# Reordering TensorE's work within the steps of a selective-scan stage

## The edit

TensorE's order within a step is changed. The contraction of a tile (16 products) is done in two halves at the beginning of the first and second step of the next tile; the transposes and one half of the direct term come at the beginning of the third step, the projection and the other half at the beginning of the fourth. After that piece comes the norm's product, where there is one, and the drive of two steps ahead last. VectorE gates a tile one step earlier, and ScalarE's two copies move to the third and fourth step of the same tile. The counts of the semaphores follow.

```diff
--- before.py
+++ after.py
@@ -924,13 +924,13 @@
             return min(t // STEPS + 1, NC)
 
         def norm_at(t):
-            return t // STEPS + max(t - 3, 0) // 4 + max(t - 6, 0) // 4
+            return t // STEPS + max(t - 2, 0) // 4 + max(t - 3, 0) // 4
 
         def turn_at(j):
-            return 2 * j + norms_until(4 * j + 6)
+            return 2 * j + norms_until(4 * j + 5)
 
         def project_at(j):
-            return 2 * j + 1 + norms_until(4 * j + 9)
+            return 2 * j + 1 + norms_until(4 * j + 6)
 
         block = ctx.enter_context(nc.Block())
 
@@ -1043,44 +1043,47 @@
                     mm = pe.matmul(N[:, DI:DI + D], yT[:, c], out_w[:, c], start=(c == 0), stop=(c == 1))
                 mm.then_inc(n_ps.sem, 1)
 
-            def direct(j):
-                if j:
+            def direct(j, c):
+                if j and c == 0:
                     pe.wait_ge(yg_ok.sem, yg_ok.at(j - 1))
-                for c in range(2):
-                    pe.matmul(Y[:, 0:DI], xc[:, j % RING, c], d_diag[:, c], start=(c == 0), stop=False,
-                              skip_group_check=True)
-
-            def contract(j):
+                pe.matmul(Y[:, 0:DI], xc[:, j % RING, c], d_diag[:, c], start=(c == 0), stop=False,
+                          skip_group_check=True)
+
+            def contract(j, half):
                 s = j % RING
-                pe.wait_ge(v_ok.sem, v_ok.at(4 * j + 3, 4))
-                if norms_until(4 * j + 3):
+                if half == 0:
+                    pe.wait_ge(v_ok.sem, v_ok.at(4 * j + 3, 4))
                     pe.wait_ge(c_ok.sem, c_ok.at(norms_until(4 * j + 3) - 1))
-                for n in range(4):
+                for n in (2 * half, 2 * half + 1):
                     for q in range(4):
                         mm = pe.matmul(Y[q * B:(q + 1) * B, 0:DI], cd[:, s, q, n * B:(n + 1) * B],
                                        h[:, (4 * j + q) % HR, n * DI:(n + 1) * DI], start=False, stop=(n == 3),
                                        skip_group_check=True)
-                mm.then_inc(y_ok.sem, 1)
+                if half:
+                    mm.then_inc(y_ok.sem, 1)
 
             drive(0)
             drive(1)
             for t in range(L):
                 j = t // 4
+                if t % 4 == 0 and j:
+                    contract(j - 1, 0)
+                if t % 4 == 1 and j:
+                    contract(j - 1, 1)
+                if t % 4 == 2:
+                    if j:
+                        turn(j - 1)
+                    direct(j, 0)
+                if t % 4 == 3:
+                    if j:
+                        project(j - 1)
+                    direct(j, 1)
+                if t % STEPS == 0:
+                    norm(t)
                 if t + 2 < L:
                     drive(t + 2)
-                if t % STEPS == 0:
-                    norm(t)
-                if t == 0:
-                    direct(0)
-                if t % 4 == 0 and j:
-                    contract(j - 1)
-                if t % 4 == 1 and j > 1:
-                    project(j - 2)
-                if t % 4 == 2 and j:
-                    direct(j)
-                    turn(j - 1)
-            contract(NTILE - 1)
-            project(NTILE - 2)
+            contract(NTILE - 1, 0)
+            contract(NTILE - 1, 1)
             turn(NTILE - 1)
             project(NTILE - 1)
 
@@ -1138,17 +1141,16 @@
                 if t + 1 < L:
                     decay_exp(t + 1, 0)
                     decay_exp(t + 1, 1)
-                if t % 4 == 2 and j > 1:
-                    projected(j - 2)
+                if t % 4 == 2 and j:
+                    turned(j - 1)
+                if t % 4 == 3 and j:
+                    projected(j - 1)
                 if t % STEPS == 0:
                     norm(t)
                 if t + 2 < L:
                     decay_tanh(t + 2)
                 if t % STEPS == 0:
                     scale_c(t)
-                if t % 4 == 3 and j:
-                    turned(j - 1)
-            projected(NTILE - 2)
             turned(NTILE - 1)
             projected(NTILE - 1)
 
@@ -1196,7 +1198,7 @@
                 decayed(t, 1)
                 driven(t, 0)
                 driven(t, 1)
-                if t % 4 == 2 and t > 4:
+                if t % 4 == 1 and t > 4:
                     gated(t // 4 - 1)
             gated(NTILE - 1)
```

## The program it belongs to

```python
def step(h, inp):
    dA_t, dB_t, x_t, C_t, t = inp
    h = h * dA_t + dB_t * x_t[:, :, None]
    nrm = jnp.sqrt(jnp.sum(h * h, axis=(1, 2), keepdims=True))
    fac = jnp.minimum(20.0 / (nrm + 1e-08), 1.0)
    h = jnp.where(t % 10 == 0, h * fac, h)
    y = jnp.einsum('bdn,bn->bd', h, C_t) + D_param * x_t
    return (h, y)
...
x_out = x_ssm * (gate * jax.nn.sigmoid(gate)) @ W_out.T
```

## Baseline

| | value |
|---|---|
| median of 3 runs | 1850.32 us (1845.96 to 1851.58) |
| profiled execution, its time and its span | 1846.92 us, 1845.1 us |
| busy over the span | PE 1522.8 us, VectorE 1463.3 us, ScalarE 1173.9 us, GpSimd 1093.5 us |
| additions `h = a + U` (460 recorded) | first at 703.1 us, last at 1444.4 us |
| busy in 1090 to 1140 us, in the scan | PE 44.74, VectorE 45.23, ScalarE 41.23, GpSimd 42.18 of 50 us |
| mean granted clock of TensorE there | 0.86 |

### Profiler output for the unedited kernel

The page is one execution under the profiler, slowest core; times in us unless marked ns, Lnnn a source line. Parts: engine busy times, 40 slices in busy tenths (PEclk is TensorE's granted clock), DMA queues, the critical chain, the costliest instruction groups (busy, mean ns, idle before and its releaser), DMA issues. The chain is left out here.

```text
span 1845.1 us, 33311 instructions
## 1 busy us (share of the span) xinstructions
PE 1522.8 (83%) x10392; PEld 916.8 (50%) x10392; DVE 1463.3 (79%) x2711; ACT 1173.9 (64%) x1916; POOL 1093.5 (59%) x724
## 2 busy tenths in 40 slices
PE   4998899998888877888888888888888477787866
PEld 2444444444444434555555555555555266665652
DVE  4788888787888756888889888888889378788757
ACT  3556555555556537888788887888888355555534
POOL 3555555555555537878878787787878433333300
PEclk8999989999999996888788887888878698989978
DMA  4555555666555578555565555555555312121002
GB/s 133 158 172 155 171 155 169 177 186 194 181 154 164 153 227 170 137 138 145 139 152 137 136 146 141 149 137 143 144 143 132 111 50 68 45 60 54 2 1 91
DMA packets 275110, 245.50 MB, mean 133 GB/s; under 512 B 22832, under 2 KB 245040, under 8 KB 274992
## 3 DMA queue, kind: packets, MB, share of 16 engines
q1 hardware_dynamic: 274992, 244.05, 48.3%
HBM read 159.56 MB, written 84.41 MB: 132 GB/s over the span
## 5 line engine op out<-in xcount | busy, mean ns | idle before, releaser
L991 POOL TENSOR_TENSOR s_z<-s_a,s_dtb 128x1024 f32<-128x1024 f32 x256 | 596.3, 2364 | 8.4 <-DMA s_dtb<-dt 8.4
L1016 PE MATMUL s_U<-s_dtx,s_bd 32*128 32x256 f32 x2048 | 334.1, 449 | 103.5 <-DVE s_h L1182 71.4
L328 POOL TENSOR_TENSOR m_hid<-m_hb,m_cb 128x512 f32<-128x512 f32 x128 | 201.6, 1575 | 277.9 <-DVE m_hb L681 277.9
L1167 DVE TENSOR_TENSOR s_a<-s_h,s_dA 128x512 f32<-128x512 f32 x512 | 326.8, 679 | 34.0 <-ACT s_dA L1106 33.2
L1016 PEld LDWEIGHTS s_U<-s_dtx,s_bd 32*128 32x128 f32 x2048 | 198.9, 207 | 209.9 <-DVE s_h L1182 121.3
L1106 ACT ACTIVATE s_dA<-s_z 128x512 f32<-128x512 f32 x512 | 286.3, 592 | 11.9 <-DVE s_a L1167 6.1
L1182 DVE TENSOR_TENSOR s_h<-s_a,s_U 128x512 f32<-128x512 f32 x460 | 293.3, 677 | 0.0
L1098 ACT ACTIVATE s_z<-s_z 128x1024 f32<-128x1024 f32 x256 | 267.0, 1043 | 5.2 <-POOL s_z L991 5.2
L550 ACT ACTIVATE m_sl<-m_gu 128x512 f32<-128x512 f32 x144 | 85.7, 595 | 226.0 <-PE m_gu L386 225.7
L1060 PE MATMUL s_Y<-s_h,s_cd 128*32 128x256 f32 x2048 | 187.0, 529 | 0.2 <-DVE s_h L1182 0.2
L385 PE MATMUL m_gu<-m_xnT,m_gate_w 128*128 128x512 f32 x288 | 160.2, 640 | 0.0
(11 more groups left out here) (180 smaller groups left out, 2728.5 us busy)
## 6 DMA issues: line engine op xcount, KB each, us to landing
m_cb<-cs SPq DMA_DIRECT2D x64, 512.0 KB, 8.4
bcd<-m_bcd SPq DMA_DIRECT2D x32, 1024.0 KB, 12.0
s_dtb<-dt SPq DMA_DIRECT2D x256, 128.0 KB, 2.9
s_dtx<-dtx SPq DMA_DIRECT2D x128, 128.0 KB, 3.0
s_bd<-bcd SPq DMA_DIRECT2D x128, 128.0 KB, 3.1
s_cd<-bcd SPq DMA_DIRECT2D x256, 64.0 KB, 2.9
G<-m_G SPq DMA_DIRECT2D x16, 512.0 KB, 3.0
xc<-m_xc SPq DMA_DIRECT2D x16, 512.0 KB, 11.7
```

Of the source, the lines that this page charges most:

```text
L328: pool.tensor_tensor(hid[:, s], hb[:, s], cb[:, p, j], ALU.mult).then_inc(hid_ok.sem, 1)
L991: pool.tensor_tensor(z[:, t % ZR].rearrange("p (n d) -> p n d", n=4), a16[:], dtb[:, j % RING, t % 4].unsqueeze(1).broadcast_to([P, 4, DI] ...
L1016: mm = pe.matmul(U[:, t % 2, n // 2, n % 2 * DI:(n % 2 + 1) * DI], bd[r, s, q, n % 2 * P:(n % 2 + 1) * P], dtx[r, s, q], start=True, stop= ...
L1167: v.tensor_tensor(a[:, at], h[:, (t - 1) % HR, at], dA[:, at], ALU.mult).then_inc(v_ok.sem, 1)
```

## A guess before measuring

It took VectorE's recurrence in the scan, plus about 87 us of idle time on its path, as the bound. Norm 21 + decays 15 - gated output 2 = 34 us off 1850.3 gave 1816 us, range 1798 to 1838.

## Measured

The kernel now needs 14.1% more time.

The changed kernel takes 2107.78 us (median of 4 runs, 2107.74 to 2109.69) against 1850.18 us of the kernel before, measured beside it: a ratio of 1.1407, with a 95% interval of 1.1386 to 1.1428. It is 14% slower, where 1816 us had been predicted.

A forecast was written before the change was run, and what follows sets the result against it.

The forecast's parts named there:

- The waits it started from: VectorE's idle time in the scan, about 87 us: norm's product 42.1, ScalarE's decays 33.2, gated output 11.4; none for U.
- no step leaving TensorE an idle microsecond: TensorE's new order in the scan: no idle microsecond, after which the granted clock had fallen; counted within the 15 us for decays.
- Norm, 21 us to be gained: Norm steps: with the drive behind, the norm's product starts about 1 us earlier; 0.8 us times 26 taken.
- Decays, 15 us to be gained: VectorE's 33.2 us waiting for ScalarE's decays: projection comes two steps after its turn, so ScalarE waits less; 15 us off.
- Gated output, a loss of 2 us: VectorE's gating asks for Y one step earlier; fits by about 0.2 us at full clock, not after a half-clock norm.
- The way to be slower that the prediction named: TensorE idles ahead of each norm's product, clock stays half, VectorE waits some 1.5 us in most tiles; slower: chance 0.07.
- The price of 25 us: That slower way's total for the kernel: 1850 + 90 - 20 - 15 - 30 for the clock's recovery, about 1875 us.

## Review

### Why the prediction was wrong

The main cause: the change cut TensorE's work besides the drives (the products that make the input term U) into pieces of at most 2.1 us at half clock, the one-column norm product apart, and put a drive between any two. With that order TensorE's clock, at 1.2 GHz when the scan began, never rose again: in 750 to 1440 us it was 0.50 against 0.84 before, with none of the 41 rises that the kernel before had there. At half clock TensorE's work of a tile takes 15.24 us and is the longest of all engines', and VectorE waited 234.8 us for Y where it had waited 11.4. Moving one call, half of the direct term, so that a run of 2.9 us without a drive arose, brought the clock back to 0.68 and the time to 1976.27 us; putting the whole contraction back brought 1890.97 us.

The steps of the prediction, one by one:

- The waits it started from: VectorE never waits for U, only for the norm's product, the decays and the gated output. True of the kernel before, at a mean clock of 0.84, but for a wait of 17.3 us for the factor, which stayed as it was. In the changed kernel VectorE doesn't wait for U either. But that TensorE's work as a whole fits behind VectorE's was taken as a property of the order, and it was one of the clock.
- The step that failed: the clock was treated as something that idle time takes away, so that an even load would keep it. The prediction counted on no step leaving TensorE an idle microsecond. It didn't ask what the clock, at half when the scan begins, rises behind, and its sum has no term for it. TensorE was then busy 683 of 690 us at half clock, and with 128 products added once, in one block, the clock rose, held for 24 us, fell at the next norm step behind 1.75 us of idle time, and was at half for the 785 us that followed.
- Norm, 21 us to be gained: the wait was 49.0 us and not 42.1 less 21. At full clock the mechanism may be there: behind the 128 added products a norm waited 0.56 us, where the least of the 26 waits before was 0.87 and their mean 1.62. It is one norm of 26.
- Decays, 15 us to be gained: 62.0 us of waits, 28.8 more than before. In one tile of the changed kernel ScalarE stood still for 1.53 us until the projection at half clock was done, and VectorE then waited 0.99 us for the decays.
- Gated output, a loss of 2 us: the loss was 223.4 us. The prediction let Y come in time at full clock and late only after a norm at half clock. That named the right place; mis-sized was how often, in all of 64 tiles, and by how much, 4.17 us in most of them.
- The way to be slower that the prediction named, TensorE's idle time ahead of the norm's product holding the clock at half, had the right symptom and the wrong cause. With the drive put back ahead of that product the kernel took 2110.14 us, with no rise; with the product left there and the whole contraction put back the clock did rise. The price of 25 us was far too low as well, for it let the clock recover between norms.

The Trainium skill ("TensorE: Matmul & The Clock Gate", "Part 1: The HAM clock gate") says that the throttled state is the default and that activity releases it. The two levels, and a fall behind idle time, are in these traces. But 683 us of busy TensorE out of 690, in the changed kernel, released nothing. So a full busy share in the profile doesn't tell that the clock will rise, and here the measurement decides.

Two things stay open. First, what a drive lacks: its products read 32 partitions where the others read 128, and no run changed that alone. The runs only show that contraction, added products, projection and direct term can all be part of the run behind which the clock rises, and that it never rose where a drive parted them into pieces of at most 2.1 us. The norm's one-column product doesn't serve: 3.4 us without a drive, made of it, 0.35 us of idle time, the projection and half of the direct term, brought no rise, where 2.9 us of projection and direct term did. So the mere absence of a drive isn't what counts; whether the unbroken run or the density of those products in time does is not told apart. Second, with the whole contraction back the changed order is still 44 us slower than the kernel before. Its trace has half as many rises (20 for 41), but is of an execution 40 us longer than the median; over the whole execution the clock was 0.84 in the three shorter ones, against 0.87 to 0.88 before. The idle time of the norm steps may have a part in it, but no run isolates it.

### What to carry to other kernels

Before breaking a long block of TensorE work into even pieces, look in the trace for where the granted clock rises and what TensorE did just before; if all the rises stand at that block, as here, splitting it puts the clock at risk. Work out TensorE's time at 1.2 GHz too: where that exceeds the next engine's time (15.2 us against 9.9 us a tile here), an order that costs nothing at full clock can stay at half. And where TensorE is busy for nearly 100% of the time at a clock of 0.50, as here, try joining its pieces into a longer run before taking work away.

### What the runs showed of the hardware that was not expected

- TensorE stayed at 1.2 GHz for about 1000 us while it was busy 99% of the time, and came back to full clock for part of the time when needless products were added: 2107.8 us without, 1950.5 us and a mean clock of 0.80 with 8 more products in each of 64 tiles.
- Where a few products stand can matter more than how many there are: half of the direct term, 1.06 us at half clock, moved from one step to the next gave 132 us.
- Of the kernels run here the one whose clock rose most often was the fastest: the kernel before, with 41 rises in 690 us.
